# A four-layer graph network: the order of gathers, scores and attention blocks

**Trace summary.** The page is one execution under the profiler, slowest core; times in us unless marked ns, Lnnn a source line. Parts: engine busy times, 40 slices in busy tenths (PEclk is TensorE's granted clock), DMA queues, the critical chain, the costliest instruction groups (busy, mean ns, idle before and its releaser), DMA issues.

```text
span 2496.9 us, 13520 instructions
## 1 busy us (share of the span) xinstructions
PE 968.1 (39%) x3694; PEld 564.3 (23%) x3694; DVE 1247.9 (50%) x2404; ACT 502.2 (20%) x874; POOL 1488.9 (60%) x1462
## 2 busy tenths in 40 slices
PE   0101011012861668276656466446666366300000
PEld 0000000011441244024234324224444233200000
DVE  8788977977252341556351642577777732100000
ACT  0000000000221442001343132146565222100000
POOL 7777677777777750000770076623775377777777
PEclk9999999999995889577888588879888788655555
DMA  3731133321220111001012306222333000000000
GB/s 98 281 121 46 45 89 85 81 50 54 86 85 13 34 53 36 20 0 52 20 54 89 145 12 141 55 63 89 99 104 89 25 12 12 11 11 11 12 11 11
DMA packets 132375, 150.01 MB, mean 60 GB/s; under 512 B 79837, under 2 KB 99937, under 8 KB 129353
## 3 DMA queue, kind: packets, MB, share of 16 engines
q1 hardware_dynamic: 45762, 74.55, 8.9%
q0 software_dynamic: 46208, 37.50, 7.4%
q10 hardware_dynamic: 40320, 37.04, 4.8%
HBM read 75.70 MB, written 74.08 MB: 60 GB/s over the span
## 4 chain that ended last, share of the span: by engine, by line
POOL 46%; PE 19%; issue 18%; DVE 7%; ACT 5%; DMA 4%; POOLq 1%; SPq 0%; ACTq 0%; DVEq 0%
POOL big L540 24%; POOL out L550 16%; PE ps L850 8%; POOL work L545 4%; POOL upd L550 3%; ACT big L690 3%; PE ps L921 2%; PE ps L916 2%; PE ps L913 2%; DVE big L1578 2%; PE ps L922 1%; DMA edge_rows<-attS 1%; PE ps L878 1%; DMA row<-big 1%; ACT work L654 1%
## 5 line engine op out<-in xcount | busy, mean ns | idle before, releaser
L545 POOL DMA_INDIRECT work<-table,from x132 | 144.1, 1092 | 435.8 <-issue 310.3
L550 POOL DMA_INDIRECT out<-rest,src_end x196 | 202.3, 1032 | 115.8 <-issue 62.1
L540 POOL DMA_INDIRECT big<-in_x,src_id x196 | 204.5, 1043 | 62.6 <-issue 62.6
L540 POOL DMA_INDIRECT big<-attN,edge_id x196 | 193.7, 988 | 72.2 <-issue 61.2
L550 POOL DMA_INDIRECT out<-big,dst_end x196 | 192.6, 982 | 66.1 <-issue 64.7
L540 POOL DMA_INDIRECT big<-in_x,big x200 | 195.0, 975 | 61.7 <-issue 61.7
L962 PE MATMUL ps<-ident,rest 128*128 128x128 f32 x160 | 50.3, 441 | 461.0 <-DVEq L1281 461.0
L540 POOL DMA_INDIRECT big<-row,src_row x112 | 118.7, 1060 | 119.9 <-DVE work L1706 71.9
L1288 DVE TENSOR_TENSOR rest<-rest 128x128 f32<-128x128 f32 (+1 forms) x510 | 171.3, 336 | 17.6
L1289 DVE TENSOR_TENSOR rest<-rest 128x128 f32<-128x128 f32 (+1 forms) x510 | 165.3, 324 | 0.0
L1547 DVE SCALAR_TENSOR_TENSOR big<-ps,cols,work 128x896 f32<-128x896 f32 x42 | 48.3, 1151 | 223.2 <-ACT work L659 223.2
(11 more groups left out here) (313 smaller groups left out, 2508.9 us busy)
## 6 DMA issues: line engine op xcount, KB each, us to landing
edge_rows<-attS SPq DMA_DIRECT2D x14, 1134.0 KB
row<-work SPq DMA_DIRECT2D x7, 1792.0 KB
big<-in_x ACTq DMA_DIRECT2D x49, 256.0 KB, 3.0
out<-big ACTq DMA_DIRECT2D x49, 256.0 KB, 2.1
table<-work SPq DMA_DIRECT2D x21, 448.0 KB, 2.5
attS<-big ACTq DMA_DIRECT2D x7, 1134.0 KB, 4.5
attN<-big SPq DMA_DIRECT2D x8, 988.8 KB
work<-upd SPq DMA_DIRECT2D x14, 448.0 KB, 3.4
```

Of the source, the lines that this page charges most:

```text
L540: nc.gpsimd.indirect_dma_start(out=o, out_offset=None, in_=t, in_offset=bass.IndirectOffsetOnAxis(ap=index[:, m:m + 1], axis=0)).then_inc( ...
L545: nc.gpsimd.indirect_dma_start(out=o, out_offset=None, in_=t, in_offset=bass.IndirectOffsetOnAxis(ap=index[:, m:m + 1], axis=0), bounds_ch ...
L550: nc.gpsimd.indirect_dma_start(out=t, out_offset=bass.IndirectOffsetOnAxis(ap=index[:, m:m + 1], axis=0), in_=i, in_offset=None, bounds_ch ...
```

**Starting point.**

| | before |
|---|---|
| median of three runs | 2496.46 us |
| profiled execution | 2498.65 us, span 2496.9 us |
| mean granted TensorE clock | 0.813 |
| GpSimd busy | 1488.9 us (60%) |
| VectorE busy | 1247.9 us (50%) |
| TensorE busy, matmuls | 968.1 us (39%) |
| ScalarE busy | 502.2 us (20%) |
| chain that ended last | GpSimd 46%, TensorE 19%, issue 18%, VectorE 7%, ScalarE 5%, DMA 4% |

**Reference program.**

```python
def reference(x, src, dst, edge_attr_16, edge_attr_32, edge_weight, ...):
    # L0: an edge network on x[dst] and 16 attributes, summed by src
    inp = concatenate([x[dst], edge_attr_16], axis=1)
    x = layernorm(x + segment_sum(relu(inp @ W1 + b1) @ W2 + b2, src))
    # L1: attention with 4 heads, softmax over the edges of one src
    hp = einsum('nf,hfo->hno', x, w)
    e = leaky_relu(a_src[:, src] + a_dst[:, dst] + fc_b, 0.2)
    e = exp(e - segment_max(e, src)[src])
    att = e / segment_sum(e, src)[src]
    x = layernorm(x + segment_sum(att * hp[:, dst], src).mean(heads) + bias)
    # L2: weighted sum by src
    x = layernorm(x + segment_sum(x[dst] * edge_weight, src) @ weight)
    # L3: GINE; of its five layers only the last one counts
    agg = segment_sum(relu(x[src] + edge_attr_32), dst)
    x = layernorm(x + relu(relu(((1 + eps) * x + agg) @ W1.T + b1) @ W2.T + b2))
    return x
```

**Patch.**

1. GpSimd issues the x-by-src gathers of the first four blocks, then the first update, then the gathers of the last three blocks, each block with a semaphore of its own. The local part of layer 0 is done for four blocks ahead of the first dense lot, for the other three behind the dst half of the scores.
2. The scores are computed in two halves, dst ends first. The maximum over a segment is taken of the dst half alone, since the src half is the same for all edges of a segment and leaky relu is increasing; the src half and the leaky relu are then applied to both scores and maxima.
3. The attention runs in pairs of blocks, one in each lane, with the heads of both interleaved and the next head's spread issued ahead of the product of this one.
4. The 16 attributes (`a16`) and the weight of each edge are copied out of the gathered rows into tiles that stay on chip; the copy of the rows in memory (`attS`) and its loads in layers 0 and 2 are gone. The turns of the next edge block are issued ahead of the network of this one, and the weighting of layer 2 is interleaved with the "other" blocks of layer 1.
5. The join of the two lists comes ahead of the neighbours of the second list; those, and the constants of the attention, come behind the edge network.

```diff
             for b in range(NB):
                 if b >= 2:
-                    pool.wait_ge(atts_out[b % 2], 32 * uses(b))
+                    pool.wait_ge(feat_out[b % 2], 16 * uses(b))
...
-            for b in range(NB):
-                for i, m in tiles(b):
-                    gather(S[:, b * W + i * F:b * W + (i + 1) * F], x, sG, m, gx)
+            def x_src(blocks):
+
+                for b in blocks:
+                    for i, m in tiles(b):
+                        gather(S[:, b * W + i * F:b * W + (i + 1) * F], x, sG, m, gx[b])
+
+            x_src(range(EARLY))
...
-            for L in range(3):
-                updates(L)
+            updates(0)
+            x_src(range(EARLY, NB))
+            updates(1)
+            updates(2)
...
-                act.dma_start(rows128(attS, b), att_buf[b % 2]).then_inc(atts_out[b % 2], 16)
...
+                nc.scalar.activation(a16[:, b * n:(b + 1) * n].rearrange("p (m f) -> p m f", f=16), rows[:, :, A16:A16 + 16], ACT.Copy)
+                nc.scalar.activation(weight[:, b * KB * C:(b + 1) * KB * C], rows[:, :, AW], ACT.Copy)
...
+            edge_turns(0)
+            for b in range(NB):
+                if b + 1 < NB:
+                    edge_turns(b + 1)
+                edge_mlp(b)
+            table_rows(0, T1, cen)
+            begin(1, before["turn", 0, 1])
+            index_tiles((t0, t1, t2))
+            for b in range(EARLY):
+                turn_src(b, b % 2)
+            begin(1, before["back", 0])
+            carries(shb)
+            pe.wait_ge(idx_rdy, 3)
+            local(0, range(EARLY), T2, cen)
+            dense_end(0)
+            for b in range(NB):
+                pe_ln_rows(b % 2, before["other", 0, b], blk(D, b))
...
+            for q in range(SUB):
+                r = mm(ps[0][0], wSc[:, 1, q, :], blk(D, q, SW), start=q == 0, stop=q == SUB - 1)
+            r.then_inc(pe_n[0], 1)
+            for back in range(2):
+                carries_packed(back)
+            q = 0
+            for b in range(EARLY, NB + 1):
...
+                while (q + 1) * SW <= b * W:
+                    r = mm(ps[0][0], wSc[:, 0, q, :], blk(S, q, SW), start=q == 0, stop=q == SUB - 1)
+                    q += 1
+                if b < NB:
+                    turn_src(b, 1)
+                    local(0, (b,), T2, cen, 1)
...
+            for g in range(STAGES):
+                k, h = divmod(g, HEADS)
+                for l in range(2):
+                    pe.wait_ge(dve_n[l], first[l].dve + 1 + g + max(g - 1, 0) // HEADS)
+                    if g + 1 < STAGES:
+                        spread(l, g + 1)
+                    if k and h == 0:
+                        pe.wait_ge(dve_n[l], first[l].dve + 5 * k + 1)
+                    mm(ps[l][1], wH[:, h, :], (HB, AB)[h % 2][l][:, 0:SW], start=h == 0, stop=h == HEADS - 1).then_inc(pe_n[l], 1)
...
+            for b in range(NB + 1):
+                if b < NB:
+                    pe_ln_rows(b % 2, before["other", 1, b], blk(D, b))
+                if b:
+                    l, n = (b - 1) % 2, before["msg", 2, b - 1]
+                    begin(l, n)
+                    pe.wait_ge(act_n[l], n.act + 1)
+                    turn_tiles(l, 0, lambda k: AB[l][:, k * P:(k + 1) * P])
...
-            net_join(srt[0], srt[1], 0, 11)
+            net_join(srt[0], srt[1], 0, 6)
...
+            packed_scan(mx_, sc_, ns8, pf8, True, False)
+            packed_scan(mx_, mx_, ne8, qb8, True, True)
+            for b in range(EARLY, NB):
+                ln_out(1, before["local", 0, b], blk(S, b), zero_c)
+            dve.wait_ge(pe_n[0], before["score_src",].pe + 1)
+            v.tensor_tensor(sc_, sc_, ps[0][0][:, 0:SW], ALU.add)
+            link(v.tensor_tensor(mx_, mx_, ps[0][0][:, 0:SW], ALU.add))
+            v.scalar_tensor_tensor(out=sc_, in0=sc_, scalar=0.2, in1=sc_, op0=ALU.mult, op1=ALU.max)
+            link(v.scalar_tensor_tensor(out=mx_, in0=mx_, scalar=0.2, in1=mx_, op0=ALU.mult, op1=ALU.max))
+            v.tensor_tensor(sc_, sc_, mx_, ALU.subtract).then_inc(e_rdy, 1)
```

More of the change, by code:

```diff
@@ L117, in count_steps @@
         if L == 1:
-            step(0, "score", "score", 0)
-        for b in range(SUB if L == 1 else NB):
-            step(b % 2, ("edge", "attend", "scale")[L], "msg", L, b)
+            for b in range(SUB):
+                step(b % 2, "attend", "msg", 1, b)
+        elif L == 0:
+            for b in range(NB):
+                step(b % 2, "edge", "msg", 0, b)
         before["sums", L] = Count(*now[1])
@@ L285, in build @@
         ga = [sem("att_rows0"), sem("att_rows1")]
-        atts_out = [sem("atts_out0"), sem("atts_out1")]
-        gx = sem("x_src_rows")
+        feat_out = [sem("features_out0"), sem("features_out1")]
+        gx = [sem(f"x_src_rows{b}") for b in range(NB)]
         pe_n = [sem("pe_lane0"), sem("pe_lane1")]
@@ L441, in _ @@
                              nat_att[0:EP, i * ER8 * ATT:(i + 1) * ER8 * ATT]).then_inc(attn_out, 16)
-            after_sort(1, 2)
-            masks_out(1)
+            sorted_out(1, 2)
             after_list(0, 3)
-            for i in range(2):
-                sp.wait_ge(atts_out[i], 32 * uses(NB + 1 - i))
+            sp.wait_ge(idx_rdy, 2)
+            neighbours(1)
             def lane_done(l, n):
@@ L463, in store, with updates_in @@
                 sp.dma_start(ap, RI[l]).then_inc(st_n[l], 16)
-            def edge_rows(b):
-                sp.dma_start(RA[:, :], rows128(attS, b)).then_inc(ra_in, 16)
-            for L in range(3):
[L470 to L475, removed]
+            def updates_in(L):
+                sp.wait_ge(upd_n, L + 1)
+                for b in range(NB):
+                    l = b % 2
+                    if b < 2:
+                        lane_done(l, before["other", L, b])
+                    else:
+                        sp.wait_ge(pe_n[l], before["other", L, b - 2].pe + 1)
+                    sp.dma_start(RI[l], rows128(upd, b)).then_inc(ld_n[l], 16)
+            for L in range(3):
+                if L == 1:
                     sp.wait_ge(att_rdy, 1)
@@ L491, in _ @@
                         sp.dma_start(o, mask_d[0][m].rearrange("(k o w) -> k o w", o=1, w=SW).to_broadcast([F, HEADS, SW])).then_inc(pieces_in, 16)
+                    masks_out(1)
                 if L < 2:
-                    sp.wait_ge(upd_n, L + 1)
-                    for b in range(NB):
-                        load(b % 2, before["other", L, b], rows128(upd, b))
+                    updates_in(L)
                 else:
@@ L602, in updates @@
                 pool.sem_inc(upd_n, 1)
-            for L in range(3):
-                updates(L)
+            updates(0)
+            x_src(range(EARLY, NB))
+            updates(1)
+            updates(2)
+            pool.wait_ge(idx_rdy, 3)
+            for i in range(2):
+                pool.wait_ge(feat_out[i], 16 * uses(NB + 1 - i))
             def put(s, t, index, blocks):
@@ L788, in act_last @@
                 one(nc.scalar.activation(v, v, ACT.Exp, scale=-0.5), l)
[L790 to L831, removed]
@@ new lines, in edge_in @@
+            def edge_in(b):
+                l, n = b % 2, before["msg", 0, b]
+                wait_pe(l, n.pe + 1)
+                copy(l, blk(D, b), ps[l][1][:, 0:W])
+                wait_pe(l, n.pe + 2)
+                copy(l, AB[l][0:64, :], ps[l][0][0:64, 0:W])
+            edge_in(0)
+            for b in range(NB):
+                if b + 1 < NB:
+                    edge_in(b + 1)
+                l, n = b % 2, before["msg", 0, b]
+                act_relu(l, n.pe + 3, HB[l][:, :], 1, b1a_c)
+                act_relu(l, n.pe + 4, X3[l][:, :], 0, b1a_c)
@@ new lines, in _ @@
+            for b in range(NB):
+                act_rows_out(b % 2, before["table", 0, b])
+            for b in range(EARLY):
+                act_rows_in(b % 2, before["turn", 0, b], blk(S, b))
+            for b in range(EARLY):
+                act_ln(b % 2, before["local", 0, b], zero_c)
+            dense_end(0)
+            for b in range(NB):
+                act_ln(b % 2, before["other", 0, b], zero_c)
+            wait_pe(0, before["score",].pe + 1)
+            one(nc.scalar.activation(sc_, ps[0][0][:, 0:SW], ACT.Identity, bias=fcb_c), 0)
@@ new lines, in _ @@
+            for b in range(EARLY, NB):
+                act_rows_in(1, before["turn", 0, b], blk(S, b))
+                act_ln(1, before["local", 0, b], zero_c)
+            act.wait_ge(e_rdy, 1)
+            nc.scalar.activation(sc_, sc_, ACT.Exp).then_inc(e_exp, 1)
+            for b in range(NB):
+                act_rows_out(b % 2, before["table", 1, b])
+            for b in range(NB):
+                act_ln(b % 2, before["local", 1, b], cb_c)
+            dense_end(1)
+            for b in range(NB):
+                act_ln(b % 2, before["other", 1, b], cb_c)
+                l, n = b % 2, before["msg", 2, b]
+                wait_pe(l, n.pe)
```

(206 more changed lines are left out.)

217 lines of the change are left out of this document (56 added, 161 removed).

**Predicted.** The prediction took GpSimd's gathers to bound the kernel up to the first update. Savings of 70 (earlier subtraction) + 30 (paired attention) + 25 (weights) = 125 us gave 2370 us, range 2325 to 2420.

**After the run.** Change in run time: -2.6%.

The kernel takes 2437.86 us (median of four runs, 2426.03 to 2441.1) against 2498.75 us before (four runs as well): 60.9 us less, about half of the 126 us that were forecast. The recorded ratio, which is not that of the two medians, is 0.974 with a 95% interval of 0.9693 to 0.9787, so that 53 to 77 us are possible. The profiled execution took 2441.1 us, the longest of the four, with a span of 2439.1 us and a mean granted clock of 0.815.

A forecast was written before the change was run, and what follows sets the result against it.

The forecast's parts named there:

- GpSimd's order bounds the kernel up to the first update: Before the first update: GpSimd issues one gather per 1.25 us; moving 84 behind the update takes out 105 us before it.
- the late gathers (those 84) end near 922: Behind the first update, which would end near 817: the 84 moved gathers run under layer norm, dst scores and maxima.
- the subtraction ahead of the exponential follows 23 us later, 70 us earlier than before: Last block's turn, norm and src scores take 23 us after the gathers; subtraction done at 945 instead of 1014.
- The table was taken to be ready near 695: Before the first update: join and edge network also come earlier, so the update's table is ready near 695.
- the maxima would hide under the late gathers: Between first update and exponential: the 84 gathers run under layer norm, dst scores and maxima; no separate size given.
- the early dense blocks (work for nodes without edges) come close to delaying this, but fit: Ahead of the exponential: early dense blocks nearly delay the earlier subtraction but fit; no size given.
- the attention in pairs saves 30 us: Attention stage: TensorE is busy 81.25 of 119 us; pairs bring it near TensorE's own time, about 30 us less.
- weights on chip save 25 us, with 13 us already charged for the interleaved turns: The stretch 1367 to 1405, which only refetches weights, goes; turns lengthen the layer-norm loop by 13 us: 25 us less.
- the earlier start is kept to the end: End of the kernel: GpSimd's scatters are unchanged, so the earlier start is kept, 125 us in all.
- The branch for a slower kernel: Update still at 794.79, late gathers end at 1027, exponential 36 us late, pairing and weights nothing: 2532 us; slower 0.05.

**Why the prediction was right in direction and wrong in size.**

The main cause of the measured 60.9 us: the first update (GpSimd's copying of the first layer's sums to the dst ends) starts 76.6 us earlier, because 84 gathers moved behind it and its table is ready earlier, which is worth about 30 us in the end, and the attention blocks run in pairs, worth about 29 us. With all gathers put back ahead of the update the kernel took 2468.2 us, with the pairs alone undone 2467.1 us, against 2437.9 us for the whole change. The other parts bring next to nothing. The earlier table without the new order of the gathers brought the subtraction ahead of the exponential no earlier (1016.3, against 1013.5 before). The new order without the earlier table wasn't run; by an estimate from the traces it would bring nothing either, so that the 30 us need both.

- **That GpSimd's order bounds the kernel up to the first update, and that moving the gathers brings the update forward,** was right. The update landed 70.8 us earlier, at 844.9 instead of 915.7.
- **That the late gathers (those 84) end near 922, with layer norm, scores and maxima done under them, and that the subtraction ahead of the exponential follows 23 us later, 70 us earlier than before,** was the step that failed most: the gathers ended at 961.9, and the subtraction came 25.8 us earlier. It failed in its start and in its overlap.
  - The start was mis-sized. The table was taken to be ready near 695, and the update could start only at 718.2, with GpSimd idle for 40.7 us before it. The edge network's first block was 30.9 us earlier, 23.6 us of this by the earlier join and the rest by the constants that moved behind the network, but the network got no faster: 14.1 us in most blocks against 13.8 before. From there on, 127 us instead of 122 for the update, 8 us from its landing until the late gathers began (852.8), and 109 us instead of 105 for these make up the rest of the 40 us.
  - The overlap didn't hold. Three gathered blocks are not processed as they land: TensorE and VectorE do layer norm, dst scores and maxima first, then one late block after the other in one of the two lanes (each with its own accumulator tiles), 42.5 us for the three, and the forecast charged for one. That 23 us behind the last gather came out near (26.8 us to the subtraction's end) was luck, as the engines reached the last block about 3 us after its rows had landed. With a fifth block gathered in GpSimd's idle time the gathers ended at 923.1, as forecast, and the subtraction was done only at 974.7, 51.6 us behind them and not 23 (2419.2 us for the kernel).
- **That the maxima would hide under the late gathers** was only half right. With the maxima left out, TensorE waited 13.96 us for the gathers, the subtraction came 4.6 us earlier and the kernel didn't gain measurably (2433.4 us). With the fifth block ahead as well, the subtraction came 29.4 us earlier than in the changed kernel (987.68 to 958.30; 2407.6 us), and 15.5 us earlier than with the fifth block alone. Two limits of nearly the same length lay side by side, and the forecast had priced only one, too short.
- **That the early dense blocks (work for nodes without edges) come close to delaying this, but fit,** was right: they end on VectorE at 851.0, and the update's rows are turned from 855.6. With a fifth block ahead they no longer fit, and cost 4 us.
- **That the attention in pairs saves 30 us** was right. Its products and scans took 75.9 us instead of 110.2 us with pairs undone. In the stage TensorE's busy time fell from 81.25 us before to 65.44 us, as its granted clock rose from 0.74 to 0.94; with pairs undone it was 82.0 us at 0.75.
- **That weights on chip save 25 us, with 13 us already charged for the interleaved turns,** failed: 3 us came of it. The loads of the weights are gone, but the turned (transposed) weights are put into the accumulator tile that the next block's centering needs, so that a block of the layer-norm loop takes 13.4 us where it took 5.9 us. With the turned weights put into the other tile of the lane the loop took 6.7 us a block and the kernel 2404.4 us, 33.5 us less than the change as made.
- **That the earlier start is kept to the end, since GpSimd's scatters are unchanged,** holds as far as the traces can tell. From the local part of layer 2 to the first output scatter the changed kernel takes 523.7 us instead of 519.3 us. The six kernels of the experiments have the changed kernel's program there, and from the third update to the first scatter they take 528.5 to 538.9 us, the changed kernel 538.8 and the one before 534.5: the 4 us are within this spread.
- The branch for a slower kernel (the update still at 794.79) didn't come. Its late gathers are put at 1027, where the forecast's own terms give 794.79 + 122 + 105 = 1022.

The sum of the forecast was 70 + 30 + 25 us; the traces show 26 + 33 + 3, less these 4 us: 58 us.

**What to carry to other kernels.**

When a queue of transfers is reordered, write down for each one not only when the issuing engine is free but when its inputs are ready and when its consumer, in program order, gets to it: here 40.7 us of GpSimd's time stood empty in front of the update, and the late blocks, which landed behind it, waited for work that was put ahead of them. When two loops are interleaved, look at which accumulator tiles they share: a tile that one loop fills and another engine must empty before the other loop may write it made the two loops one serial chain here, 13.4 us a block instead of 6.7. If one limit is removed and nothing is won, take out the next one as well before calling the first one harmless. And where a forecast's interval between two points comes out right, move the first point and see whether the second follows: here the gathers moved by 38.8 us and the subtraction by 13.9.

**What the runs showed of the hardware.**

The same four centering matmuls took 3.33 us in the loop where TensorE had waited 3.66 us before them, and 1.67 us in the loop where it hadn't waited. The granted clock over the loop was 0.76 in the first and 1.00 in the second, so that in the first a part of the matmuls ran at 1.2 GHz instead of 2.4 GHz: from 1315.90 to 1319.30, behind the wait, it was 0.50, and from 1323.20 to 1325.90, behind the matmuls, 1.00 again (first line: the loop of the changed kernel; second: that of the one with the other tile; columns: stretch, length, PE, PEld, DVE, ACT, POOL, clock, DMA share, GB/s).

```profile
1277.00:1343.00 66.00, 43.12 (x152) 29.07 (x152) 21.15 (x17) 19.02 (x20) 0.00 (x0) 0.76 0.07 21
```

```profile
1276.00:1313.00 37.00, 29.52 (x155) 20.34 (x153) 21.71 (x16) 21.70 (x23) 0.00 (x0) 1.00 0.14 44
```

Of the 6.8 us by which a block of the first loop is longer, 3.66 us are the wait itself, and 1.66 us (3.33 - 1.67) and 1.38 us (3.10 - 1.72) are matmuls at the lower clock: the wait is paid nearly twice. The Trainium skill, on the page "TensorE: Matmul & The Clock Gate", Part 1, says that the throttled state is the default and that activity releases it. These two loops agree: the clock was low behind the wait of 3.66 us and high again behind the matmuls, and it was at 2.4 GHz throughout in the loop without that wait.

Most of GpSimd's gathers took 0.94 us each, but three took 1.82 us, and the one ahead of these 1.12 us, while VectorE ran the seven corrections of the sums, each with a mask and a tile as inputs on chip (in the kernel with five blocks ahead, VectorE's line first):

```profile
698.56 7.53 DVE L1688 SCALAR_TENSOR_TENSOR big<-first_seg,cols,big 128x896 f32<-128x896 uint8 x7
...
699.40 1.12 POOL L549 DMA_INDIRECT big<-in_x,src_id  x1 [0.30 <-issue]
700.83 1.82 POOL L549 DMA_INDIRECT big<-in_x,src_id  x1 [0.30 <-issue]
702.96 1.82 POOL L549 DMA_INDIRECT big<-in_x,src_id  x1 [0.31 <-issue]
705.08 1.82 POOL L549 DMA_INDIRECT big<-in_x,src_id  x1 [0.30 <-issue]
707.21 0.94 POOL L549 DMA_INDIRECT big<-in_x,src_id  x1 [0.30 <-issue]
```

The Trainium skill's "GPSIMD Engine Reference", section 1 (Specifications), says that GpSimd shares its on-chip memory interfaces with VectorE and contends with VectorE instructions that have two inputs there; the trace agrees, with 1.82 us against 0.94 us, though no run takes VectorE's corrections away to show that they are the cause.
